# Key stage: the token-major modulated input made on GpSimd from rows loaded by DMA, in place of turns back on TensorE

**Profile.** One profiled execution on the slowest core, in us unless ns is written; L12 is line 12 of the kernel. 1 busy time (PEld: TensorE's weight loads), 2 busy tenths in 40 slices (PEclk: granted clock), 3 DMA queues, 4 the chain that ended last, 5 costly groups with the idle time before them and its releaser, 6 DMA issues. The chain is left out here.

```text
span 658.2 us, 12513 instructions; the slowest of 8 cores (653.0 to 658.2 us)
## 1 busy us (share of the span) xinstructions
PE 575.0 (87%) x3964; PEld 450.6 (68%) x3964; DVE 519.4 (79%) x1467; ACT 382.4 (58%) x753; POOL 480.5 (73%) x604
## 2 busy tenths in 40 slices
PE   5999999999997999999999999768888878837567
PEld 4766656666664877887877887668877777415567
DVE  3778877777777889888888888845999996589964
ACT  3686767676754566556656656648998751123331
POOL 3378776676646889999999999854899984357760
PEclk9999999999999999999999999989999998555565
DMA  8300000000002111211531111010011110000000
GB/s 229 85 3 0 2 0 2 2 0 1 2 0 69 33 33 46 57 33 33 128 82 34 48 50 33 15 36 1 33 49 49 49 33 1 0 1 2 5 5 9
DMA packets 15041, 21.37 MB, mean 32 GB/s; under 512 B 2384, under 2 KB 9600, under 8 KB 14848
## 3 DMA queue, kind: packets, MB, share of 16 engines
q1 hardware_dynamic: 14976, 20.58, 11.4%
HBM read 20.12 MB, written 0.39 MB: 31 GB/s over the span
## 5 line engine op out<-in xcount | busy, mean ns | idle before, releaser
L1096 POOL TENSOR_TENSOR qry_weigh<-qry_qf,qry_ksb 128x512 f32<-128x512 f32 x64 | 94.2, 1472 | 0.7 <-issue 0.5
L1145 ACT ACTIVATE qry_qf<-qry_qf 128x512 f32<-128x512 f32 x64 | 40.2, 628 | 86.6 <-DVE qry_qf L1022 86.6
L547 POOL TENSOR_TENSOR key_half<-key_sq 128x256 f32<-128x256 f32 x64 | 46.8, 731 | 39.1 <-ACT key_sq L786 39.1
L1257 PEld LDWEIGHTS mid_O<-w_G,qry_qnT 128*128 128x128 f32 x512 | 61.5, 191 | 5.7 <-ACT qry_qnT L1170 3.2
L1100 POOL TENSOR_TENSOR qry_wsum<-qry_weigh 128x256 f32<-128x256 f32 x64 | 60.7, 948 | 5.0
L1257 PE MATMUL mid_O<-w_G,qry_qnT 128*128 128x128 f32 x512 | 62.9, 276 | 1.6 <-ACT qry_qnT L1170 1.5
L677 PE MATMUL mid_E<-key_arg,w_h 128*128 128x512 f32 x128 | 60.0, 592 | 0.0
L380 DVE TENSOR_REDUCE key_rmax<-mid_D 128x1 f32<-128x512 f32 x64 | 43.9, 686 | 20.2 <-PE mid_D L91 20.2
L1088 POOL TENSOR_TENSOR qry_shift<-qry_sq 128x256 f32<-128x256 f32 x64 | 48.5, 758 | 14.0 <-ACT qry_sq L1139 14.0
L1034 DVE SCALAR_TENSOR_TENSOR qry_qn<-qry_qf,qry_den 128x1024 f32<-128x1024 f32 x32 | 50.7, 1584 | 1.1
L536 POOL TENSOR_TENSOR key_kfs<-key_arg 128x512 f32<-128x512 f32 x32 | 41.0, 1283 | 9.3 <-ACT key_arg L792 9.3
(11 more groups left out here) (309 smaller groups left out, 1744.4 us busy)
## 6 DMA issues: line engine op xcount, KB each, us to landing
qry_ksb<-ks_rows SPq DMA_DIRECT2D x16, 512.0 KB, 4.9
ffn_rows<-mod_rows SPq DMA_DIRECT2D x16, 256.0 KB, 3.1
w_wq<-in_L_ffn_w_q SPq DMA_DIRECT2D x1, 1024.0 KB, 11.3
w_x<-in_L_attn_x SPq DMA_DIRECT2D x1, 768.0 KB, 10.8
w_G<-in_L_attn_Wk SPq DMA_DIRECT2D x1, 512.0 KB, 3.5
w_G<-in_L_attn_Wq SPq DMA_DIRECT2D x1, 512.0 KB, 6.7
w_G<-in_L_attn_Wv SPq DMA_DIRECT2D x1, 512.0 KB, 9.5
w_G<-in_L_attn_Wo SPq DMA_DIRECT2D x1, 512.0 KB, 11.9
```

What stands on the lines that cost most here:

```text
L547: nc.gpsimd.tensor_tensor(half[:, u, :, :], heads[:, :, 0:DH // 2], heads[:, :, DH // 2:DH], ADD).then_inc(sq_halved, 1)
L1096: nc.gpsimd.tensor_tensor(weigh[:, cols], qf[:, n % 3, cols], ksb[:, b % 2, cols], MUL).then_inc(weighed, 1)
L1257: last = nc.tensor.matmul(pO[:, 0, 0:D], qnT[:, p, :], kv[:, b, p, :], start=(p == 0), stop=(p == PAIRS - 1))
```

**Timings so far.**

| | before |
|---|---|
| median of 3 runs | 659.57 us (659.1 to 671.68) |
| profiled execution, its own time | 659.99 us |
| its span, slowest of 8 cores | 658.2 us (653.0 to 658.2) |
| busy over the span | PE 87%, DVE 79%, POOL 73%, ACT 58% |
| granted TensorE clock, 60 to 189 us | 1.00 |

**Computes.**

```python
mod = (_silu(L0_c) @ L0_wmod).reshape(16, 6, 1, -1)
sa, ca, ga, sb, cb, gb = (mod[:, i] for i in range(6))
h = _layernorm(x, axis=-1) * (1 + ca) + sa          # x: 16 x 256 x 128
# inside _L0_attn_ref(h, ...), 16 heads of 64:
k = jnp.einsum('bnd,dhk->bnhk', h, Wk)
kf = _softmax_kernel_feats(k, proj, False)          # exp(k.proj - |k|^2/2 - max), the max over all
kv = jnp.einsum('bnhm,bnhd->bhmd', kf, v)           # kernel: G = h^T kf first, Wv and Wo later
den = jnp.einsum('bnhm,bhm->bnh', qf, jnp.sum(kf, axis=1))
...
x = x + ga * attention(h)
h = _layernorm(x, axis=-1) * (1 + cb) + sb
x = x + gb * experts(h)
```

**Patch.** The turn back and ScalarE's copy are gone. TensorE makes the first two modulations a second time, as rows (batches x 256 channels); VectorE copies them out of PSUM and adds one to the second; a DMA writes them to DRAM, and for each batch a DMA spreads its row over the 128 partitions (128 KB). GpSimd multiplies the normalised input by 1 + ca and adds sa, in place, between the first and second halving of the batch's own iteration (before the first halving of iteration 3 for the first batch). TensorE's group `qT1` now waits for the rows' copies as well.

```diff
@@ -157,7 +157,7 @@
     )
 
 
-def key_stage(nc, w, tiles, banks, t, io):
+def key_stage(nc, w, tiles, banks, t, io, h_rows):
 
 
     st6, mv, rs, ve, nb, nm, hT, sq, half, diag, arg, kfs, ksr, rmax, bmax, cmax, ncmax = (
@@ -171,7 +171,7 @@
     pG = [banks[f"E{u}"][:] for u in range(2)]
     stats, var_e, rstd = t.sem("stats"), t.sem("var_e"), t.sem("rstd")
     agg, centred = t.sem("agg"), t.sem("centred")
-    xn_ready, xT_ready, hT_ready, h_back, h_ready = (t.sem(n) for n in ("xn_ready", "xT_ready", "hT_ready", "h_back", "h_ready"))
+    xn_ready, xT_ready, hT_ready, h_scaled, h_ready = (t.sem(n) for n in ("xn_ready", "xT_ready", "hT_ready", "h_scaled", "h_ready"))
     kfs_ready = t.sem("kfs_ready")
     h_split, sq_halved = t.sem("h_split"), t.sem("sq_halved")
     k_ready, k_squared, sq_summed = t.sem("k_ready"), t.sem("k_squared"), t.sem("sq_summed")
@@ -203,6 +203,15 @@
     ln2 = corner(3, DFF + 2 * D + 5 * BATCH, [P, 2])
     gt = w["G"][:, SPARE - 4, 0:8 * BATCH].rearrange("p (a b c) -> p a b c", a=2, b=4)
     raw = corner(4, 8 * BATCH, [P, 6, BATCH])
+    rowm = corner(4, 14 * BATCH, [BATCH, 2, D])
+
+    EARLY = 4
+
+    def rows_of(b):
+
+        first = w["G"][:, SPARE - 4, 14 * BATCH + 2 * D:14 * BATCH + 6 * D]
+        home = first if b < EARLY else w["G"][:, BATCH - 1, 0:4 * D]
+        return home.rearrange("p (q v d) -> p q v d", q=2, d=D)[:, b % 2, :, :]
 
     def opening(name):
 
@@ -214,10 +223,12 @@
     proj_turned, proj_kept, vec, mod_made, mod_raw, mod_kept = (
         opening(n) for n in ("proj_turned", "proj_kept", "vec", "mod_made", "mod_raw", "mod_kept"))
     bias_moved, bias_made = opening("bias_moved"), opening("bias_made")
+    rows_loaded = [opening(f"rows_loaded{i}") for i in range(2)]
     grouped, high_ready, wk_first, wk_split, kept_dve, kept_act = (opening(n) for n in ("grouped", "high_ready", "wk_first", "wk_split", "kept_dve", "kept_act"))
     x, mod, ident = w["x"], w["mod"], w["ident"]
 
     sums_row = pG[0][:, 0:SEQ]
+    mod_row = pG[0][0:BATCH, SEQ:2 * SEQ]
     w["rows_sem"] = opening("rows_stored")
 
     max_row, max_all = pS[0:1, 0, :], pS[:, 1, 0:1]
@@ -294,6 +305,17 @@
             (w["ln1"][:, 0:1], io["ln1_g"].rearrange("(d a) -> d a", a=1)),
         ):
             sp.dma_start(dst, src, allow_slow_non_contiguous=True).then_inc(loaded_ffn, 16)
+        def load_rows(b):
+
+            wait_free(sp, h_ready, b)
+            sp.dma_start(rows_of(b).rearrange("p v d -> p (v d)"),
+                         h_rows[b:b + 1, :].broadcast_to([P, 2 * D])).then_inc(rows_loaded[b % 2], 16)
+
+        sp.wait_ge(mod_raw, 3)
+        sp.dma_start(h_rows, rowm.rearrange("b v d -> b (v d)")).then_inc(rows_loaded[0], 16)
+        sp.wait_ge(rows_loaded[0], 16)
+        for b in range(2):
+            load_rows(b)
         for sem, count in ((loaded_c, 48), (loaded_wk, 16), (loaded_mod, 16), (loaded_wq, 32), (loaded_wvo, 32), (loaded_ffn, 128),
                            (loaded_x[0], 16), (loaded_x[1], 16), (loaded_x[2], 16)):
             sp.wait_ge(sem, count)
@@ -307,7 +329,11 @@
             sp.dma_start(rows, ksr[0:P:LOW, :]).then_inc(w["rows_sem"], 16)
 
         for b in range(BATCH - 1):
+            if b + 2 < BATCH:
+                load_rows(b + 2)
             store_row(sp, b)
+        for i in range(2):
+            sp.wait_ge(rows_loaded[i], 16 * (BATCH // 2 + 1 - i))
 
         def last_row(sp):
             store_row(sp, BATCH - 1)
@@ -344,6 +370,9 @@
         def later_modulation():
 
             dve.wait_ge(mod_made, 2)
+            V.tensor_copy(rowm[:, 0, :], mod_row[:, 0:D]).then_inc(mod_raw, 1)
+            V.tensor_scalar(rowm[:, 1, :], mod_row[:, D:2 * D], 1.0, None, ADD).then_inc(mod_raw, 1)
+            dve.wait_ge(mod_made, 3)
             V.tensor_copy(raw[:, 2:6, :].rearrange("p s b -> p (s b)"), pG[0][:, 2 * BATCH:6 * BATCH]).then_inc(mod_raw, 1)
 
         def gates(piece):
@@ -525,6 +554,16 @@
             pool.wait_ge(rstd, 2 * b + 2)
             nc.gpsimd.tensor_tensor(nb[:, q, :], nm[:, q, :], rs[:, q, :], MUL).then_inc(centred, 1)
 
+        def modulate(b, q):
+
+            if not inside(b, BATCH):
+                return
+            pool.wait_ge(xT_ready, b + 1)
+            pool.wait_ge(rows_loaded[q], 16 * (b // 2 + 2 - q))
+            nc.gpsimd.tensor_tensor(h[:, b, :, :], xn[:, b, :, :], bc(rows_of(b)[:, 1, :], 1, JT), MUL).then_inc(h_scaled, 1)
+            pool.wait_ge(h_scaled, b + 1)
+            nc.gpsimd.tensor_tensor(h[:, b, :, :], h[:, b, :, :], bc(rows_of(b)[:, 0, :], 1, JT), ADD).then_inc(h_ready, 1)
+
         def add_tokens(b, q, part):
 
             if not inside(b, BATCH):
@@ -546,7 +585,11 @@
                     heads = sq[:, u, :].rearrange("p (h k) -> p h k", k=DH)
                     nc.gpsimd.tensor_tensor(half[:, u, :, :], heads[:, :, 0:DH // 2], heads[:, :, DH // 2:DH], ADD).then_inc(sq_halved, 1)
 
+            if it == 3:
+                modulate(0, 0)
             halve(0, 0)
+            if it > 2:
+                modulate(it - 2, par)
             halve(0, 1)
             add_tokens(it - 3, 1 - par, 0)
             halve(1, 0)
@@ -586,7 +629,7 @@
             k = groups.index(s)
             if n == "q" and kind == "T":
                 if s == "qT1":
-                    pe.wait_ge(mod_raw, 1)
+                    pe.wait_ge(mod_raw, 3)
             if s == "vT0":
                 pe.wait_ge(loaded_wvo, 32)
             if k >= groups.index("qT0") + 2:
@@ -622,18 +665,11 @@
 
         def turn_x(b):
 
-            wait_free(pe, h_ready, b, depth=1)
+            wait_free(pe, hT_ready, b, per=2, depth=1)
             for i in range(JT):
                 pe.wait_ge(xn_ready, b * JT + i + 1)
                 last = nc.tensor.transpose(pT[:, 0, i * P:(i + 1) * P], xn[:, b, i, :], ident[:])
             last.then_inc(xT_ready, 1)
-
-        def turn_h(b, q):
-
-            pe.wait_ge(hT_ready, 2 * b + 2)
-            for j in range(JT):
-                last = nc.tensor.transpose(pT[:, 1, j * P:(j + 1) * P], hT[:, q, j * P:(j + 1) * P], ident[:])
-            last.then_inc(h_back, 1)
 
         def project(b, j, u, keys):
 
@@ -693,6 +729,7 @@
                 project(b, 0, 0, True)
             if b == 0:
                 pe.wait_ge(mod_kept, 2)
+                nc.tensor.matmul(mod_row, cs[:, 3, :], wmod[:, 0:2 * D], start=True, stop=True).then_inc(mod_made, 1)
                 modulations(range(2, 6))
                 group("qT0")
             if inside(before, BATCH):
@@ -739,8 +776,6 @@
                 add_keys(before)
             if b == 0:
                 group("vO0")
-            if inside(after, BATCH):
-                turn_h(after, 1 - par)
             if b == 0:
                 for s in ("vO1", "vO2", "vO3"):
                     group(s)
@@ -758,7 +793,6 @@
         group("kP0")
         turn_x(0)
         group("kP1")
-        turn_h(0, 0)
 
         for it in range(2, BATCH + 2):
             body(it, it % 2, it // 2)
@@ -807,21 +841,12 @@
             if b == 0:
                 act.wait_ge(mod_kept, 2)
             act.wait_ge(xT_ready, b + 1)
-            wait_free(act, h_back, b)
             wait_free(act, h_split, b)
             for dst, total in ((hT[:, q, :], w["hsum"][:, b:b + 1]), (w["hT"][0][:, b, :], None)):
                 nc.scalar.activation(dst, pT[:, 0, :], ACT.Identity, bias=mod[:, b, SA:SA + 1],
                                      scale=mod[:, b, CA1:CA1 + 1], accum_out=total).then_inc(hT_ready, 1)
 
-        def keep_h(b):
-
-            act.wait_ge(h_back, b + 1)
-            nc.scalar.activation(h[:, b, :, :], pT[:, 1, :].rearrange("p (j d) -> p j d", j=JT), ACT.Copy).then_inc(h_ready, 1)
-
         def body(it, par, pair):
-            b = it - 2
-            if inside(b, BATCH):
-                keep_h(b)
             for j in range(JT):
                 if inside(it - 2, BATCH):
                     square(it - 2, 0, j)
```

More of the change, by code:

```diff
@@ L1654, in ffn_stage, with attention_phase @@
     return dict(sync=sync, load_rows=load_rows, vector=vector, gpsimd=gpsimd, scalar=scalar, tensor=tensor, loaded=loaded)
-def attention_phase(nc, w, tiles, io, ks_rows, mod_rows):
+def attention_phase(nc, w, tiles, io, ks_rows, mod_rows, h_rows):
     with ExitStack() as ctx:
@@ L1662, in attention_phase @@
                  for n in ("K", "D0", "D1", "E0", "E1", "S", "O")}
-        key, summed = key_stage(nc, w, tiles["key"], banks, Tools(nc, ctx, "key"), io)
+        key, summed = key_stage(nc, w, tiles["key"], banks, Tools(nc, ctx, "key"), io, h_rows)
         qry, done = queries_stage(nc, w, tiles["qry"], banks, Tools(nc, ctx, "qry"), ks_rows, mod_rows, summed)
@@ L2346, in build @@
             attention_phase(nc, w, tiles, io, nc.dram_tensor("ks_rows", (BATCH * PAIRS, P), F32, kind="Internal").ap(),
-                            nc.dram_tensor("mod_rows", (BATCH * NV, D), F32, kind="Internal").ap())
```

(2 more changed lines are left out.)

**Outcome.** Run time stayed within half a per cent, up by 0.29%.

| | before | after |
|---|---|---|
| median of 10 runs beside each other | 659.81 us | 661.04 us (660.57 to 661.33) |
| ratio, 95% interval | | 1.0029 [1.0016, 1.0043] |
| profiled execution, its own time | 659.99 us | 661.19 us |
| its span, slowest core (all cores) | 658.2 us (653.0 to 658.2) | 659.4 us (656.9 to 659.4) |
| PE, DVE, POOL, ACT busy over the span | 87, 79, 73, 58% | 88, 79, 76, 57% |

The change costs 0.29% by the ratio, about 1.9 us of 659.8; the two medians are 1.2 us apart. A gain of 2.1 us was forecast, and the measured median lies just above the range's upper end of 661.0 us.

A forecast was written before the change was run, and what follows sets the result against it. The prediction took TensorE's list of matmuls to bound the steady iterations. From 659.6 us it took 2.7 us for the removed turns back and added 0.6 us for the opening: 657.5 us, range 655.0 to 661.0 us (8 in 10).

The forecast's parts named there:

- TensorE bounds the steady iterations, and the turns back cost their slot there: Steady iterations: TensorE busy for all 10.75 us; removing two turns saves 0.19 us in each of fourteen, 2.7 us.
- GpSimd absorbs its 1.5 us: Steady iterations: two added GpSimd operations bring it to 8.9 of 10.75 us; second halving 0.4 us late, caught up inside the iteration.
- The row loads stay hidden: Steady iterations: row loads are issued an iteration ahead and should stay hidden; no cost was counted.
- The opening loses 0.6 us net: Opening: one more TensorE product, about 0.4 us, and two VectorE copies, net of its own removed turn back: 0.6 us.
- the opening's own turn back: Opening: removing this turn was taken to give time back, netted within the 0.6 us loss; no separate size given.
- the later stages should only move earlier: Stages after the changed one: expected only to shift earlier, with no term in the sum.
- The adverse case that was named: Steady iterations: late second halving delays TensorE 0.4 us in each of 14, or first rows land late; 663 us; no separate chance.

**Why the prediction was wrong.**

The main cause of the measured outcome is TensorE's clock. The change takes a turn back out of the opening, and the idle time behind it near 30 us grows from 0.40 to 1.30 us; another, near 19 us, grows from 0.92 to 1.30 us with the added row product. Behind the later one the clock falls from 2.4 to 1.2 GHz, on every core of the two profiled executions: from the end of that idle time to the second batch's maximum it takes 14.5 us instead of 11.45, 3.0 us lost (12.50 instead of 9.81 us of it between the first and the second maximum). The forecast had no term for it. The opening's own work costs another 1.0 us, where 0.6 us net was forecast.

- **TensorE bounds the steady iterations, and the turns back cost their slot there: right, slightly too large.** 14 slots of 0.19 us, 2.7 us, were forecast; a steady iteration went from 10.75 to 10.58 us, and from the second maximum to the end of the stage it takes 157.18 us instead of 159.42, a gain of 2.24 us that every kernel without the turns in the steady iterations has.
- **GpSimd absorbs its 1.5 us: right.** It is busy 8.81 of 10.58 us and waits 0.73 us for the variance, as before. The Trainium skill, Perfetto Trace Analysis, section "GPSIMD Engine Instruction", says to time GpSimd by the spacing of starts and not by the reported durations. Here the two differ by a few per cent only: the two operations are reported at 0.75 and 0.73 us, 1.48 together, and from the first's start to the next instruction's it is 1.52 us.
- **The row loads stay hidden: right in the key stage.** With the row product moved into idle time, the later idle time filled, and all of GpSimd's work and the row loads in place, the kernel took 656.82 us beside 658.51 us of the kernel before (ratio 0.9943, interval 0.9927 to 0.9960), and the stretch from the second maximum to the last sum 157.17 us.
- **The opening loses 0.6 us net: the step that failed.** It loses 4.0 us, 1.0 in its own work and 3.0 through the clock. Its direct cost was under-sized: the added product takes TensorE 0.54 us, VectorE's two copies 0.27 us each, and the group of turns that waits for them leaves 0.38 us more of idle time. With that addition alone in the kernel before, the first maximum came 1.0 us later (counted from the first projection), and the time was 661.75 us beside 658.51. In the changed kernel it came 1.4 us later; the further 0.4 us are the clock, which falls before that maximum (2.00 us from the end of the idle time to it instead of 1.64). And the opening's own turn back was counted as a gain, but right behind it TensorE waits for VectorE's copy of the Wv Wo products: the time that it left turned into 0.9 us more of idle time, and from the end of the one idle time to the end of the other it takes 11.04 us with the turn and 11.05 without it.
- **What idle time does to the clock was missing.** 1.0 + 3.0 - 2.2 = 1.8 us, and the ratio of 1.0029 gives 1.9. Over eight profiled executions of eight cores (seven kernels, the changed one twice), with the later idle time at 1.30 us the clock fell on 26 of 32 cores, and at 0.40 us on 4 of 32. That the new GpSimd work and the loads are not needed for it was shown by the kernel before with only the row product, its copies and the opening's turn back put behind the last Wv Wo group: the same two idle times of 1.30 us, the clock down on six of eight cores, 12.46 us between the two maxima, and a ratio of 1.0043.
- **That the sum meets the ratio so well is in part luck.** In the two profiled executions the median span of the cores is 655.4 us before and 658.5 after, 3.0 us apart. Of what the sum leaves out, the way to the first projection is 0.4 us shorter and the way from the last sum to the end 1.2 us longer ("the later stages should only move earlier" was the forecast). Most of the latter is the clock again: behind the key stage TensorE idles 2.64 us in both kernels, and the low clock there lasted about 7 us on seven of eight cores of the changed kernel, and about 3 us or not at all on seven of eight before, so that TensorE's first product with the normalised queries comes 21.55 us behind the last sum instead of 20.20 (medians). Why it lasted longer is open: in the kernel before with both idle times rebuilt it did so on no core.
- **The adverse case that was named did not happen.** It had the late second halving delay TensorE in every iteration, for 663 us. The halving does start later, 2.21 us after the first instead of 1.89, and TensorE is never idle for it. Nor did TensorE wait for the first rows: on core 3 it is busy for all of the time from 32 to 44 us, in which the first sums stand.

The Trainium skill, TensorE: Matmul & The Clock Gate, section "Part 1: The HAM clock gate", has products of 512 columns 426.7 ns apart at 1.2 GHz and 215.7 ns at 2.4 GHz. The trace agrees on the first (0.43 us) and nearly on the second (0.23 us). The same section says that how long the slow stretch lasts at a kernel's start varies from run to run. The trace shows that between cores: in the kernel before, the second and the third product of the first projection, near 15 us, start 0.43 us apart on one core and 0.23 on another.

What stays open: how much the earlier idle time adds. With the later one at 1.30 us, the clock fell on 22 of 24 cores when the earlier one was 1.30 us as well, and on 4 of 8 when it was 0.38 us; these are single profiled executions. The idle time was also never varied alone: wherever it was 1.30 us, all sixteen products of 64 rows ahead of it stood in a row, and wherever it was 0.40, turns stood between them, so what the clock answers to may be either. Also open are the falls near 20 us, on two cores in one profiled execution of the changed kernel, on one in the other, and on one of the kernel with the later idle time filled.

**What to carry to other kernels.**

Before taking an instruction out of the engine that sets the time, look at what stands behind it: where that waits for another engine, nothing is won, and the longer idle time can cost more than the instruction did. The granted clock is to be read in windows of a few microseconds on every core, since the page of the changed kernel shows this fall only as an 8 and a 7 in the second and third of its 40 slices (a further 7 is the longer low clock behind the key stage). Extra work for an opening belongs where the engines that do it already wait: the same product and copies cost about 1 us at one place and no more than 0.3 us at another.

**What the runs showed of the hardware that was not expected.**

- The granted clock fell by half behind an idle time of 1.30 us on a TensorE that was otherwise busy (2.70 of the 4 us around it), and came back after about 7 us in which it was busy throughout. In the kernel before, with 0.40 us idle and 3.60 of 4 us busy, it held on all cores, but with the same two numbers it fell on two cores of a later kernel: these numbers shift the odds of a fall and don't decide it.
- The cost of one fall is steady: 3.0 to 3.1 us on each of the 24 cores where it lasted about 7 us, and 1.5 to 1.6 us on each of the six where it lasted about half as long.
- The time is that of the slowest core, so a fall on a few cores can be enough. In nine executions of the changed kernel 30 of 72 cores had spans under 656.5 us, below all eight of the profiled one, and yet the slowest took 658.8 to 659.5 us each time. How the time goes with the number of cores fallen is not shown: the falls could be counted in one execution of each kernel only.
- Sixteen products of 64 rows in a row took 1.70 us, but 2.60 us from the first to the end of the last as two groups of eight (1.14 and 1.16 us) with the turns between them. Of the 0.90 us by which the idle time grew, the turns' own slot is 0.37 us and the splitting the other 0.53.
